# Where a key slot is zeroed, how a bias row reaches PSUM, and the order of the last two key blocks

### Which function is being tuned?

```python
# x: 1024 rows of 256, cond: 6404 rows of 256, 16 heads of 16
h = layernorm(x)
q = (h @ Wq + bq) * 0.25;  k, v = split(cond @ Wkv + bkv)
q, k = fq_sym(q, axis=-1), fq_sym(k, axis=-1)    # rounded to int8 steps per row and head
v = fq_sym(v, axis=2)                            # per column, over all 6404 rows
attn = fq_unsigned(softmax(q @ k.T))             # 255 steps
x = x + tanh(g_xattn) * ((attn @ v) @ Wp + bp)
h = layernorm(x)
top = top_8(softmax(h @ router.T))               # of 64 experts
x = x + tanh(g_ffn) * (experts(h, top) + sigmoid(h @ gate) * shared(h))
```

### Which lines change?

The slot `kT[:, 1]` is zeroed in two halves by VectorE and GpSimd, no longer by ScalarE. The whole zeroing of `bk_row` goes; its load is issued first on ScalarE's queue, and TensorE makes one bias product with one contraction row, into `pq`, instead of four with 128 rows into `pk_first`. ScalarE copies it to `bk` and places it from there in the two halves of `pk_first` also. The loads of context blocks 8 to 12 and of the small weights are issued between the first near copies. The last two blocks are transposed part by part, each part as it is ready. The last block is turned after piece 2 of head 0 (before: piece 3) and taken after two of ScalarE's four roundings (before: three); the first value words are taken before the fourth. The store of block 10 moves to the SP queue, and `centre(bp)` into the loop. The last block's integer keys are made in one operation.

```diff
--- sync engine
 def near(c):
     if c == 0:
-        sp.wait_ge(made, 4); sp.wait_ge(made_dve, 1); sp.wait_ge(made_act, 1)
+        sp.wait_ge(made, 6); sp.wait_ge(made_dve, 2)
...
-sp.dma_start(bv[:, :], io["bv"]).then_inc(bv_in, 16)
 load(1)
 load(2)
+sp.dma_start(bv[:, :], io["bv"]).then_inc(bv_in, 16)
...
-for c in range(4, NC):
+for c in range(4, 8):
     load(c)
...
 near(c)
-if c >= NC - 2:
+if c == 0: load(8)
+if c == 1: load(9); load(10); (the five small loads)
+if c == 2: load(11); load(12)
+if c >= NC - 3:
     store(sp, c)
--- GpSimd
-pool.memset(bk_row[:, :], 0.0).then_inc(made, 1)
 pool.memset(ones[:, :], 1.0).then_inc(made, 1)
...
+pool.memset(kT[:, 1, 0:NK // 2].bitcast(U32), 0).then_inc(made, 1)
--- ScalarE
-act.wait_ge(made, 3)
 act.dma_start(bk_row, io["bkv"][:, 0:D]).then_inc(bk_in, 16)
+act.wait_ge(made, 1)
 nc.scalar.activation(ln2[:, 1:2], ones[:, 0:1], ACT.Sqrt)
-slot = kT[:, 1, :].bitcast(F32)
-nc.scalar.activation(slot, ones[:, 0:1].broadcast_to(list(slot.shape)), ACT.Copy, scale=0.0).then_inc(made_act, 1)
...
 act.wait_ge(marked, 1)
-nc.scalar.copy(bk[:, :], pk_first[:, 3, :]).then_inc(bk_made, 1)
+nc.scalar.copy(bk[:, :], pq[:, 0:D]).then_inc(bk_made, 1)
+act.wait_ge(bk_made, 1)
+place_bias(pk_first[:, 0:2, :])
 act.wait_ge(first_in, 16)
 nc.scalar.copy(ctx_hi[:, 0, :, 0:D], raw(0, slice(0, D))).then_inc(hi_first, 1)
 split_high(0)
-act.wait_ge(bk_made, 1)
+place_bias(pk_first[:, 2:4, :])
 place_bias(pk[:, 0:2, :])
...
-    store(act, t)
+    if c < NC - 2:
+        store(act, t)
...
+if c == NC - 2:
+    act.wait_ge(xb_ready, 2)
+    centre(bp[:, :], bp[:, :], KD)
...
-for n, (k, piece) in enumerate(((0, 0), (0, 3), (0, 1), (0, 2))):
-    if n == 3: take_turned(NC - 1)
-    (round values k, piece)
+round_values(0, 0); round_values(0, 3)
+take_turned(NC - 1)
+round_values(0, 1); keep_values(0); round_values(0, 2)
--- TensorE
+pe.wait_ge(biased, biased_count(0, half))            # project_first
...
+def turn_parts(c):
+    pe.wait_ge(turned_taken, c)
+    for part, (ready, count, rows) in enumerate((
+            (kq_ready, c, split_view(kq, b)), (rest_ready, c + 1, split_view(kr1, b)),
+            (parts_ready, c + 1, klo[b][:, :, :].rearrange("p i d -> p (i d)")))):
+        pe.wait_ge(ready, count)
+        for i in range(tiles(c)):
+            for g in range(KD):
+                mm = nc.tensor.transpose(pt[:, part, g, i * P:(i + 1) * P],
+                                         rows[:, i * D + g * P:i * D + (g + 1) * P], identb[:, :])
+    mm.then_inc(turned_ready, 1)
...
 def turn_keys(c):
+    if c >= NC - 2:
+        turn_parts(c)
+        return
...
-stay_awake(24, pq[:, 0:P])
-for bank in (pk[:, 0:2, :], pk[:, 2:4, :]):
+stay_awake(16, pv[:, 0, 0:P])
+for bank in (pk_first[:, 0:2, :], pk_first[:, 2:4, :], pk[:, 0:2, :], pk[:, 2:4, :]):
     (four marking products of 128 columns)
...
-for i in range(4):
-    mm = nc.tensor.matmul(pk_first[:, i, :], ones_f, bk_row[:, :], start=(i % 2 == 0), stop=True, skip_group_check=True)
-mm.then_inc(marked, 1)
+nc.tensor.matmul(pq[:, 0:D], ones_f, bk_row, start=True, stop=True).then_inc(marked, 1)
+stay_awake(8, pv[:, 0, 0:P])
...
-if u == 0 and c == 3:
+if u == 0 and c == 2:
     turn_keys(NC - 1)
--- VectorE
 nc.vector.memset(kT[:, 2, :].bitcast(U32), 0).then_inc(made_dve, 1)
+nc.vector.memset(kT[:, 1, NK // 2:NK].bitcast(U32), 0).then_inc(made_dve, 1)
...
-for i, j in (span,) if c == 1 else ((0, 2), (2, n)):
+for i, j in (span,) if c in (1, NC - 1) else ((0, 2), (2, n)):
     (integer keys of tiles i to j)
```

More of the change, by code:

```diff
@@ L195, in program @@
         bk = pre["bk"]
-        bk_row, ones_f = pre["h"], pre["hT"][:, 0, :]
+        bk_row, ones_f = pre["h"][0:1, :], pre["hT"][0:1, 0, :]
         x, ident, identb, ones, bv, sq, sv, vinv, vm = (
@@ L243, in program @@
         first_in, hi_first, lo_first = sem("first_in"), sem("hi_first"), sem("lo_first")
-        made, made_dve, made_act, ident_in, k_half = (
-            sem(n) for n in ("made", "made_dve", "made_act", "ident_in", "k_half"))
+        made, made_dve, ident_in, k_half = (
+            sem(n) for n in ("made", "made_dve", "ident_in", "k_half"))
         identb_ready, marked, biased, bk_made = (
@@ L305, in biased_count @@
         def biased_count(c, half):
-            return 2 * c + half - 1
+            return 2 * c + half + 1
         def v_out(c, n):
@@ L379, in near @@
                 if c == 0:
-                    sp.wait_ge(made, 4)
-                    sp.wait_ge(made_dve, 1)
-                    sp.wait_ge(made_act, 1)
+                    sp.wait_ge(made, 6)
+                    sp.wait_ge(made_dve, 2)
                 sp.wait_ge(turned_taken, c + 1)
@@ L411, in _ @@
             sp.dma_start(bq[:, :], io["bq"].broadcast_to([P, D])).then_inc(q_in, 16)
-            for c in range(4, NC):
+            for c in range(4, 8):
                 load(c)
[L414 to L419, removed]
+            small = ((wp[:, :, :], io["Wp"].rearrange("(k p) n -> p k n", p=P)),
+                     (bp[:, :], io["bp"].broadcast_to([P, D])),
+                     (gates[:, 0:1], io["g_xattn"].broadcast_to([P, 1])),
+                     (gates[:, 1:2], io["g_ffn"].broadcast_to([P, 1])),
+                     (router[:, :, :], io["router"].rearrange("(k p) n -> p k n", p=P)))
             for c in range(NC):
@@ L426, in _ @@
                 near(c)
-                if c >= NC - 2:
+                if c == 0:
+                    load(8)
+                if c == 1:
+                    load(9)
+                    load(10)
+                    for dst, src in small:
+                        sp.dma_start(dst, src).then_inc(ffn_in, 16)
+                if c == 2:
+                    load(11)
+                    load(12)
+                if c >= NC - 3:
                     store(sp, c)
@@ L430, in _ @@
                     sp.wait_ge(q_stored, 16 * PARTS)
-                    sp.wait_ge(made, 5)
+                    sp.wait_ge(made, 4)
                     sp.dma_start(qT[0:QR, :, :], qT_d.rearrange("g (h d) t n -> (d t) (g h) n", d=HD)).then_inc(q_loaded, 16)
@@ L455, in _ @@
         def _(pool):
-            pool.memset(bk_row[:, :], 0.0).then_inc(made, 1)
             pool.memset(ones[:, :], 1.0).then_inc(made, 1)
-            pool.memset(ones_f[:, :], 1.0).then_inc(made, 1)
+            pool.memset(ones_f, 1.0).then_inc(made, 1)
             pool.memset(kT[:, 0, :].bitcast(U32), 0).then_inc(made, 1)
@@ L617, in take_turned @@
                                pt[:, :, :, :].bitcast(U32)[:, :, :, 0:w]).then_inc(turned_taken, 1)
-            act.wait_ge(made, 3)
-            act.dma_start(bk_row[0:1, :], io["bkv"][:, 0:D]).then_inc(bk_in, 16)
+            act.dma_start(bk_row, io["bkv"][:, 0:D]).then_inc(bk_in, 16)
+            act.wait_ge(made, 1)
             nc.scalar.activation(ln2[:, 1:2], ones[:, 0:1], ACT.Sqrt)
-            slot = kT[:, 1, :].bitcast(F32)
-            nc.scalar.activation(slot, ones[:, 0:1].broadcast_to(list(slot.shape)), ACT.Copy, scale=0.0).then_inc(made_act, 1)
             act.wait_ge(wk_in, 16)
@@ L661, in _ @@
                                    pq[:, 0:P].bitcast(BF16)).then_inc(q_taken, 1)
-                    act.wait_ge(made, 6)
+                    act.wait_ge(made, 5)
                     nc.scalar.copy(q0[0:HD, :], pq[0:HD, 0:KC // 8].bitcast(BF16)).then_inc(q_taken, 1)
@@ L671, in _ @@
                     nc.scalar.activation(tgates[:, :], gates[:, :], ACT.Tanh).then_inc(tanhs, 1)
+                if c == NC - 2:
+                    act.wait_ge(xb_ready, 2)
+                    centre(bp[:, :], bp[:, :], KD)
                 if 6 <= c < 6 + KD:
                     centre(wpc[:, c - 6, :], wp[:, c - 6, :], c - 6)
-            act.wait_ge(xb_ready, 2)
-            centre(bp[:, :], bp[:, :], KD)
             take_turned(NC - 2)
-            act.wait_ge(vsteps, 3)
-            for n, (k, piece) in enumerate(((0, 0), (0, 3), (0, 1), (0, 2))):
[L680 to L683, removed]
             def keep_values(n):
@@ L690, in keep_values, with round_values @@
                                v_bank(n)[0:m, 0:k * D].bitcast(U32)).then_inc(v_kept, 1)
+            def round_values(k, piece):
+                out, values, inverse = rounding(k, piece)
+                nc.scalar.activation(out, values, ACT.Copy, scale=inverse).then_inc(v_rounded_act, 1)
+            act.wait_ge(vsteps, 3)
+            round_values(0, 0)
+            round_values(0, 3)
+            take_turned(NC - 1)
+            round_values(0, 1)
+            keep_values(0)
+            round_values(0, 2)
             def exp(u):
@@ L708, in take_packed @@
                                    pw[:, :, :].rearrange("p g n -> p (g n)").bitcast(U32)).then_inc(packed_taken, 1)
-            for n in range(3):
+            for n in range(1, 3):
                 keep_values(n)
@@ L797, in project_first @@
                 for half, i in enumerate((0, 2)):
```

(32 more changed lines are left out.)

### What did one profiled run look like?

How to read it: one execution, slowest core, us unless ns; L and a number is a source line. 1 busy time by engine, 2 the same in 40 slices (tenths; PEclk the granted TensorE clock), 3 DMA queues, 4 the chain that set the end, 5 groups by cost and what they waited for, 6 DMA issues and landing times.

```text
span 285.6 us, 6283 instructions; the slowest of 8 cores (282.5 to 285.6 us)
## 1 busy us (share of the span) xinstructions
PE 260.4 (91%) x2488; PEld 199.5 (70%) x2488; DVE 247.5 (87%) x428; ACT 227.6 (80%) x240; POOL 215.7 (76%) x165
## 2 busy tenths in 40 slices
PE   7989999999999968878998888888888899999996
PEld 6778899888888846445555555545555698788884
DVE  4598886999988998999999999999999998987731
ACT  6645677577775478999999999999999899966641
POOL 6149998688888878899988888888888996742221
PEclk9999999999999999999999999999999999999999
DMA  5999556333344344678988844445400009998000
GB/s 129 278 361 309 74 154 174 110 112 110 112 138 140 110 119 125 120 106 180 199 184 195 207 94 88 86 90 88 86 2 0 2 2 265 317 322 344 0 0 21
DMA packets 22400, 39.66 MB, mean 139 GB/s; under 512 B 4193, under 2 KB 16882, under 8 KB 21746
## 3 DMA queue, kind: packets, MB, share of 16 engines
q1 hardware_dynamic: 15152, 32.22, 44.9%
q10 hardware_dynamic: 7218, 7.03, 7.6%
HBM read 29.10 MB, written 8.32 MB: 131 GB/s over the span
## 4 chain that ended last, share of the span: by engine, by line
DVE 45%; PE 43%; ACT 4%; POOL 4%; issue 2%; DMA 1%; DVEq 0%; POOLq 0%
DVE s L1244 38%; PE pk L791 10%; PE pacc L1102 5%; PE pt L850 4%; PE pv L85 3%; PE pv L86 3%; PE pv L87 3%; PE pgu L85 2%; PE pgu L87 2%; PE pgu L86 2%; ACT vint L683 2%; DMA h<-in_bkv 1%; PE po L982 1%; POOL kr L477 1%; POOL klo L480 1%
## 5 line engine op out<-in xcount | busy, mean ns | idle before, releaser
L1244 DVE TENSOR_SCALAR_CACHE_REDUCE s<-ps 128x1024 f32<-128x1024 f32 (+2 forms) x112 | 117.1, 1107 | 1.9 <-PE ps L937 1.2
L534 POOL TENSOR_SCALAR pT<-words 128x2048 bf16<-128x2048 uint8 (+1 forms) x56 | 87.4, 1579 | 8.4 <-ACT words L703 4.7
L696 ACT ACTIVATE e<-s,bias,sq 128x6404 uint8<-128x6404 f32 x15 | 85.9, 5728 | 2.1 <-POOL bias L513 1.3
L937 PE MATMUL ps<-kT,qT 128*128 128x512 bf16 (+2 forms) x208 | 62.0, 373 | 10.3 <-DVE s L1244 6.9
L982 PEld LDWEIGHTS po<-v,pT 128*128 128x128 bf16 (+1 forms) x832 | 26.5, 96 | 8.6 <-POOL pT L534 5.1
L477 POOL TENSOR_TENSOR kr<-kq 128x1024 f32<-128x1024 f32 (+1 forms) x13 | 24.3, 1871 | 10.7 <-DVE kq L1182 10.7
L467 POOL TENSOR_TENSOR ctx_lo<-vT,ctx_hi 128x1024 fp32r<-128x1024 f32 (+2 forms) x12 | 26.0, 2165 | 8.4 <-ACT ctx_hi L585 8.4
L937 PEld LDWEIGHTS ps<-kT,qT 128*128 128x128 bf16 x208 | 13.9, 97 | 25.4 <-DVE s L1244 22.2
L791 PE MATMUL pk<-wkv_hi,ctx_hi 128*128 128x256 f32 x94 | 27.5, 293 | 1.5 <-DVE ctx_lo L1129 1.2
L588 ACT COPY pk<-bk 128x512 f32<-128x512 f32 (+1 forms) x24 | 13.9, 580 | 18.7 <-DVE kint L1177 18.7
L982 PE MATMUL po<-v,pT 128*128 128x16 bf16 (+1 forms) x832 | 27.8, 170 | 1.0 <-POOL pT L534 0.3
(11 more groups left out here) (227 smaller groups left out, 625.7 us busy)
## 6 DMA issues: line engine op xcount, KB each, us to landing
w<-in_experts SPq DMA_DIRECT2D x16, 768.0 KB, 11.5
kT<-kT_parts SPq DMA_DIRECT2D x13, 600.4 KB, 6.4
vT<-in_ctx SPq DMA_DIRECT2D x11, 512.0 KB, 11.1
kT_parts<-turned ACTq DMA_DIRECT2D x11, 384.0 KB, 4.6
kT_parts<-turned ACTq DMA_DIRECT2D x11, 240.0 KB, 3.2
kT<-turned SPq DMA_DIRECT2D x36, 48.0 KB, 2.8
wkv<-in_Wkv SPq DMA_DIRECT2D x2, 256.0 KB, 5.4
vT<-in_ctx SPq DMA_DIRECT2D x2, 256.0 KB, 5.1
```

Source lines behind the costliest of these rows:

```text
L534: nc.gpsimd.tensor_scalar(*unpacking(u % 2, g), 1.0, 0.0, ALU.mult, ALU.add).then_inc(unpacked, 1)
L696: nc.scalar.activation(e8[:, u % 2, :], s[:, u % 2, :], ACT.Exp, bias=bias[:, u % 2:u % 2 + 1], scale=sq[:, u:u + 1], accum_out=sums[:, u: ...
L937: mm = nc.tensor.matmul(ps[:, piece_buffer(u, c), b - a:b - a + m], qT[:, u, :], kT[:, u % NEAR, b:b + m], start=True, stop=True)
L1244: nc.vector.tensor_scalar(s[:, j, a:a + w], ps[:, piece_buffer(u, c), 0:w], 1.0, None, ALU.mult, ALU.max, accum_out=smax[:, j, c:c + 1]).t ...
```

### How fast was the old version?

| | before |
|---|---|
| median of 3 runs | 286.15 us (285.7 to 286.51) |
| profiled execution's own time | 287.46 us |
| its span on the slowest core | 285.6 us (cores: 282.5 to 285.6) |
| TensorE busy | 260.4 us, 91% |
| VectorE busy | 247.5 us, 87% |
| ScalarE busy | 227.6 us, 80% |
| GpSimd busy | 215.7 us, 76% |
| chain that ended last | VectorE 45%, of it the score copies (L1244) 38%; TensorE 43% |
| score copies, L1244 | 112 of 1.107 us mean, 117.1 us in all |
| placing the bias, L588 | 24 of 0.580 us mean |
| block 1's key products start, in the chain of waits | 17.73 us |
| last stretch of the chain with TensorE alone | up to 71.5 us |
| one head of VectorE's score copies, in the chain | one starts at 151.38, the next at 158.84 us: 7.46 us |

### What did the forecast say?

TensorE was taken as the chain from 17.7 to 71.5 us, then VectorE at 7.46 us a head. 1.9 + 1.25 - 0.2 = 2.95 us gave 283.2 us, 8 times in 10 between 281.9 and 284.8.

### Did it help?

Run time went up by 2.3%.

| | before | after |
|---|---|---|
| median | 286.33 us (4 runs) | 292.51 us (4 runs, 291.77 to 294.26) |
| ratio to before | | 1.0232, 95% interval 1.0173 to 1.0292 |
| profiled execution's own time | 287.46 us | 294.26 us |
| its spans by core | 282.5 to 285.6 us | 283.5 to 292.4 us |
| mean granted clock by core | 0.994 to 1.000 | 0.977 to 1.000 |

Predicted were 283.2 us. The kernel became 2.3% slower, with an interval of 1.7 to 2.9%.

What follows compares the result with a forecast made beforehand.

Steps and rivals of the forecast that it cites:

- they land long before use: Loads of blocks 8 to 12, issued behind the near copies, still land many microseconds before use; no time put down.
- The start: TensorE's first context block: ScalarE rounds it at about 7.3 instead of 9.5 us; 1.9 us counted for the kernel.
- TensorE passes on what it gets: TensorE is the chain from 17.7 to 71.5 us and carries the earlier start through; 1.9 us.
- The bias product: At the start, one bias product is left of eight, at about 0.47 us (3.75 / 8).
- Head 0: VectorE's score copies: last block turned and taken about 2 us earlier, waits of 0.37 and 0.88 us go; 1.25 us.
- The path to a slower time: TensorE gets last block's third part over a microsecond late, block 1 lands no sooner: about 287.3 us; slower 0.04.
- The 0.2 us for the first exponentials: After head 0, ScalarE and GpSimd come forward only about 1 us, so the first exponentials give back 0.2 us.

### Why was the prediction wrong?

**The main cause, which the prediction passed over: the loads issued late slowed the transfers that free `turned`.** It said of the loads of blocks 8 to 12, now issued behind the near copies (short copies from `turned` into `kT`), that they land long before use, and put nothing down for them or for the small weights issued among them. They do land in time; but at 35 to 60 us they share the DMA engines with the stores and near copies of the key blocks, and those have a deadline. In the kernel before core 0 moved 3.20 MB from 38 to 60 us, in the changed one 4.73 MB, at a DMA share near 1. Block 2's stores took 12.7 and 16.2 us to land there instead of 6.9 and 7.8. Its near copies took 13.0 to 13.6 us instead of 4.6 to 7.4, and were issued 2.9 us later, as SP had the loads to issue first. The buffer `turned` has two halves, so ScalarE could not take block 4 (5.92 us of waiting on the slowest core), and TensorE could not reuse its PSUM room and stopped for up to 4.4 us. Put alone into the old kernel, the late loads cost 1.85% (interval 1.4 to 2.3%), where the whole change cost 2.32%; with them issued early again the new kernel took 1.001 times the time before (interval 0.995 to 1.007). That they are the cause is shown by both.

In which shares the bytes, the small packets and the order on the SP queue do it is not shown. Bytes alone do not: with only the small loads issued early again, core 0 moved 4.88 MB in that stretch, and the kernel took 1.0046 times the time before. Small packets alone do not: with only blocks 8 to 12 issued early again there were 888 under 512 B (864 in the changed kernel, 321 before), and it took 1.0023. The queue of the near copies is not all of it: with only block 2's moved to the other queue, block 4 was copied at 58.17 us on the mean, against 58.43. In that run the stores were also issued 3.0 us later, so how much the queue does stays open.

The Trainium skill, "DMA: Bandwidth & Descriptors", section "Queues, rings and completion order", says that SP's and ScalarE's queues are rings on the same 16 engines and that an engine goes round robin between them. The trace agrees that the queues share: the 384 KB store, with no load ahead of it on its own queue, slowed from 7.8 to 16.2 us. In what turns an engine serves them no run here shows.

**The clock added to it.** On the slowest core TensorE stood 3.79 us and then ran at a granted 0.50 until about 71 us, 24 products taking 5.46 us for 3.05. On the mean core 4.6 us were lost when block 4 was copied and 5.3 at the first score copy, so what came between, low clock and all, is 0.7 us net, and 1.5 to 1.9 on the three cores with the lowest mean clock. A core whose stops were 1.03 and 2.05 us kept 1.00 and ended at 283.5 us. The length of a stop alone does not tell: another core kept 1.00 through stops of 2.60 and 1.93 us, and with only the small loads early again one fell to 0.50 after a stop of 2.04. The Trainium skill, "TensorE: Matmul & The Clock Gate", Part 1, has the two rates, half when the engine has idled and full when busy. The rows agree for this stretch: 0.50 after 3.79 us of standing, 1.00 again from about 71 us.

**The start: 1.9 us expected, under 0.5 came out.** With the new start alone the last score copy came at 222.86 us on the mean of the cores, before at 223.31. Three things were wrong. First, I read the slowest core, 6, where the first product began at 10.27 us; on the seven others it began at 8.1 to 9.0, against 6.9 to 7.5 after. Block 1's first key product at 17.73 us, from which I counted, was as untypical: six cores had it at 14.2 to 14.9. On core 6 VectorE's low part of block 1 took 3.15 us, beside GpSimd's for block 2 that had begun first; on those six it took 1.22. Second, on six cores the first twelve products now ran at half pace (0.21 us apart instead of 0.12), so the first half block was done at 10.0 to 10.4 us there, where before it was at 9.8 to 10.7. Third, the next block's rounding waits for its load: it began at 11.0 us on the mean in both kernels, ScalarE waiting for the DMA on all eight cores after. Block 1's keys came 0.6 us sooner, and the old start with late loads had them at 14.27 us, sooner still. That TensorE passes on what it gets failed as well. With the new start alone, ScalarE waited 2.3 to 5.8 us for block 0's stores on three of the eight cores (before: 3.4 us on one). That an earlier block 0 stores closer to the loads still running is a likely reason, and not shown.

The bias product was sized wrongly too, though it cost nothing: the 3.75 us of eight records were four products, so one is by that count 0.94 us and not 0.47, and it took 1.22; the bias was ready at 5.78 us all the same, on the slowest core after, and the context was rounded from 6.71.

**Head 0: 1.25 us expected, 0.9 came where it worked.** With the last block turned and taken earlier the longer wait (0.81 to 0.88 us) went, and head 0 took 7.86 us instead of 8.76, on five cores after and on all eight with the small loads early. That step held. The 0.37 us wait does not hang on the turned block and stayed. On three cores after, the change took back its own gain. The store of block 10, moved to SP's queue, landed at 112.75 us on one of them, and ScalarE, which needs its half of `turned`, took the last block at 112.81, 1.64 us late; head 0 took 8.46 us there and 8.12 on a second. With all loads early four cores paid this, with 8.5 to 8.8 us. The third is the slowest core, with 9.50 us. The end's edits were never run without the new start, and their 0.9 us is read from the traces.

**The path to a slower time**, as the prediction named it, ran over the last block's third part, late by over a microsecond, and block 1's load. The loss came by transfers that the sum did not hold. One core came near that path for another reason: on the slowest core TensorE stood 0.98 and 0.83 us around the first scores, its granted clock fell to 0.50 at 112 us, it turned the last block's three parts one after another at half pace without waiting for the third, and VectorE waited 1.69 us. One core of eight did this in four of the five kernels that turn the last block early, and none of the 24 in the three profiled kernels that turn it late. The 0.2 us for the first exponentials was a fair size: from the start of head 1 to the last score copy four cores after took 112.0 us, as six did before (the other two 113.0), and the other four 0.5 to 1.6 us more.

### What carries over to other kernels?

When a load is issued later, ask what else is moving in the stretch it goes to, and which transfer there frees a buffer: a load with much time to spare can still delay a store that has 12 us. Two deferrals that cost 0.2 and 0.5% one by one can together cost about 2%, and the bytes of the stretch did not tell which: read the time to landing of the transfer that has the deadline, and ask what its own queue must issue first. The same holds for a store moved to another queue, as block 10's was. And on eight cores, take the slack of a start from all cores: an early gain that only the slowest core shows, or that ends at a DMA, isn't a gain.

### What did the runs show that I had not expected?

- In the changed kernel, with one bias product ahead instead of four, TensorE did its first twelve real products 0.21 us apart on six of eight cores, the pitch that it later has at a granted 0.50, though the clock column reads 1.00 there. On the cores where they came 0.12 us apart, 2 and 4, the first product had started at 6.94 and 7.00 us; but with all loads early again one core that started at 7.67 us had 0.12 too. No run here separates the causes.
- VectorE's low part of block 1 took 1.22 us where GpSimd's of block 2 began after it (core 0 after: 12.89 and 13.83 us), and 3.18 us where GpSimd's had begun first (core 5 after: 12.71 and 12.42 us). Of the sixteen cores of the two profiles, three had the slow form, and it always went with GpSimd first; one core, with the two starts 0.01 us apart, had the fast one.
- 144 KB of near copies, which took 4.6 to 7.4 us before, took 13.0 to 13.6 us behind or beside about 1.5 MB of loads (core 0).
